# The jobs on q and k between the two edge groups of a pair (graph layer, one core)

### What does this kernel compute?

```python
xn = layernorm(x)
# graph part
sums = segment_sum(xn[src], dst); counts = segment_sum(1, dst)
gnn = (sums / max(counts, 1)) @ W_l.T + xn @ W_r.T + b_r
# mix: q and k normalised per head, y of second order in q.k, with its own normaliser
q, k, v = heads(xn @ Wqkv.T + bqkv)
qn = normalize(q) * scale * temperature;  kn = normalize(k) * scale
y = 0.5 * sum_m (qn.kn_m)^2 v1_m + scale^2 * sum_m (qn.kn_m) v1_m + scale^4 * sum_m v1_m
x = x + gnn + (y[1:] / y[0]) @ Wproj.T + bproj
# feed-forward: each node by its most probable expert
H = gelu(layernorm(x) @ W1 + b1); p = softmax(H @ Wg + bg); e = argmax(p)
x = x + p[e] * (H @ Wd[e] + bd[e])
```

### What was edited?

Every job moves behind the first group's products of its pair, ahead of the wait for the second group. The waits that stood before a job move with it (they are now inside the job's function). The work, its operands and what VectorE and ScalarE do are the same.

```diff
-            def pair(p):
+            def pair(p, job=None):
                 code = codes[p]
                 for g, own in ((2 * p, code), (2 * p + 1, code >> 8)):
                     ...
                     pe.wait_ge(oh_ready, g + 1)
                     pe.wait_ge(steps_ready, g + 1)
                     products(g, first)
+                    if g == 2 * p and job is not None:
+                        job()
...
             def sums():
+                pe.wait_ge(qk_scaled, T)
+                pe.wait_ge(consts_ready, 1)
+                pe.wait_ge(vz_ready, T)
...
             def transposed_qk(j):
+                pe.wait_ge(b7_free, JOB_QKT + j)
...
+            def masked_sums(j):
+                hg, (lo, hi) = halves[j][0], HALF[halves[j][1]]
+                pe.wait_ge(b7_free, JOB_U + j)
+                mm(ps[:, 7, 0:hi - lo], MA[:, hg, :], qT[:, hg, lo:hi], start=True, stop=True).then_inc(b7_full, 1)
+
+            def norms(j):
+                hg, (lo, hi) = halves[j][0], HALF[halves[j][1]]
+                pe.wait_ge(b7_free, JOB_N + j)
+                mm(ps[:, 7, 0:hi - lo], blk[:, :], uq[:, hg, lo:hi], start=True, stop=True).then_inc(b7_full, 1)
+
             for n in range(FIRST // 2):
                 pair(n)
-            pe.wait_ge(qk_scaled, T)
-            pe.wait_ge(consts_ready, 1)
-            pe.wait_ge(vz_ready, T)
-            sums()
-            pair(FIRST // 2 + JOB_M)
+            pair(FIRST // 2 + JOB_M, sums)
             for j in range(T):
-                pe.wait_ge(b7_free, JOB_QKT + j)
-                transposed_qk(j)
-                pair(FIRST // 2 + JOB_QKT + j)
...
+                pair(FIRST // 2 + JOB_QKT + j, partial(transposed_qk, j))
+            for j in range(4):
+                pair(FIRST // 2 + JOB_U + j, partial(masked_sums, j))
+            for j in range(4):
+                pair(FIRST // 2 + JOB_N + j, partial(norms, j))
```

More of the change, by code:

```diff
@@ L1 @@
+from functools import partial
 from contextlib import ExitStack
@@ L1060, in transposed_qk @@
                 ins.then_inc(b7_full, 1)
+            def masked_sums(j):
[6 more added lines that the diff above has]
+                mm(ps[:, 7, 0:hi - lo], blk[:, :], uq[:, hg, lo:hi], start=True, stop=True).then_inc(b7_full, 1)
             for n in range(FIRST // 2):
                 pair(n)
-            pe.wait_ge(qk_scaled, T)
-            pe.wait_ge(consts_ready, 1)
-            pe.wait_ge(vz_ready, T)
-            sums()
-            pair(FIRST // 2 + JOB_M)
-            for j in range(T):
-                pe.wait_ge(b7_free, JOB_QKT + j)
-                transposed_qk(j)
-                pair(FIRST // 2 + JOB_QKT + j)
[L1073 to L1082, removed]
+            pair(FIRST // 2 + JOB_M, sums)
+            for j in range(T):
+                pair(FIRST // 2 + JOB_QKT + j, partial(transposed_qk, j))
[3 more added lines that the diff above has]
+                pair(FIRST // 2 + JOB_N + j, partial(norms, j))
             for b in range(7):
```

### What does the profiler show before the change?

How to read it: one execution, slowest core, us unless ns; L and a number is a source line. 1 busy time by engine, 2 the same in 40 slices (tenths; PEclk the granted TensorE clock), 3 DMA queues, 4 the chain that set the end, 5 groups by cost and what they waited for, 6 DMA issues and landing times.

```text
span 248.6 us, 4705 instructions
## 1 busy us (share of the span) xinstructions
PE 234.3 (94%) x1422; PEld 148.8 (60%) x1423; DVE 146.3 (59%) x415; ACT 145.8 (59%) x224; POOL 31.8 (13%) x64
## 2 busy tenths in 40 slices
PE   7799999999997999999999999998899999999990
PEld 2448676665454553333388886573455578888870
DVE  2999999999999969940144649524600243323320
ACT  3998999999999968899940116433143332333000
POOL 7470000000000029000000000000630000000331
PEclk9999999999999999999999999999999999999999
DMA  6660000000000000399900000130123000000111
GB/s 233 193 220 3 1 3 5 3 3 7 3 3 3 3 3 3 96 423 423 402 12 3 1 0 0 33 134 0 38 73 107 0 1 3 0 1 3 39 34 32
DMA packets 6030, 15.82 MB, mean 64 GB/s; under 512 B 2724, under 2 KB 3783, under 8 KB 4723
## 3 DMA queue, kind: packets, MB, share of 16 engines
q1 hardware_dynamic: 4432, 12.64, 13.8%
q0 software_dynamic: 1280, 1.31, 2.0%
q10 hardware_dynamic: 288, 1.44, 1.4%
HBM read 14.08 MB, written 1.30 MB: 62 GB/s over the span
## 4 chain that ended last, share of the span: by engine, by line
PE 75%; DVE 18%; DMA 2%; ACT 1%; issue 1%; POOL 0%; DVEq 0%; ACTq 0%
PE ps L1283 17%; DVE mem L735 11%; PE ps L1221 7%; PE ps L1103 7%; PE ps L980 7%; PE ps L1267 6%; PE ps L1017 5%; PE ps L1124 5%; PE ps L1183 4%; DVE mem L738 4%; PE ps L1251 3%; PE ps L1172 2%; PE ps L1174 2%; DMA edges_sb<-in_edges 2%; PE ps L1019 1%
## 5 line engine op out<-in xcount | busy, mean ns | idle before, releaser
L529 ACT ACTIVATE mem<-ids_m,half_src 128x628 bf16<-128x628 f16 x97 | 70.6, 813 | 0.0
L1017 PE MATMUL ps<-mem 128*128 128x501 bf16 x177 | 50.2, 374 | 1.7 <-issue 1.5
L735 DVE TENSOR_SCALAR mem<-node_ids,dst_f 128x628 bf16<-128x628 f16 x157 | 51.6, 383 | 0.0
L1283 PE MATMUL ps<-mem 128*125 x192 | 41.6, 379 | 0.0
L1283 PEld LDWEIGHTS ps<-mem 128*125 128x125 f32 x192 | 36.0, 188 | 5.4
L1019 PE MATMUL ps<-mem 128*128 128x126 bf16 x177 | 38.7, 219 | 0.0
L629 ACT ACTIVATE qk_sb<-ps,sc_col 125x626 f32<-125x626 f32 (+1 forms) x40 | 28.6, 778 | 3.7 <-PE ps L1103 3.7
L1017 PEld LDWEIGHTS ps<-mem 128*128 x177 | 17.3, 98 | 21.6 <-issue 3.9
L738 DVE TENSOR_SCALAR mem<-ids_m,src_f 128x628 bf16<-128x628 f16 x60 | 23.1, 386 | 0.0
L678 ACT COPY mem<-mem 128x1000 f32 x8 | 8.2, 1030 | 19.8 <-PE ps L1283 19.8
L1103 PE MATMUL ps<-mem 32*125 32x313 f32 (+1 forms) x160 | 19.1, 472 | 0.2 <-DVE mem L808 0.2
(11 more groups left out here) (204 smaller groups left out, 279.4 us busy)
## 6 DMA issues: line engine op xcount, KB each, us to landing
mem<-in_wd SPq DMA_DIRECT2D x8, 1024.0 KB, 13.1
w_sb<-in_w SPq DMA_DIRECT2D x1, 1024.0 KB, 8.6
vz<-in_bd SPq DMA_DIRECT2D x1, 1000.0 KB
wqkv_sb<-in_w_qkv ACTq DMA_DIRECT2D x1, 768.0 KB, 6.1
x_all<-in_x ACTq DMA_DIRECT2D x1, 640.0 KB, 4.7
row<-rows_sorted SPq DMA_DIRECT2D x1, 579.7 KB
wlr_sb<-in_w_lr SPq DMA_DIRECT2D x1, 512.0 KB, 5.4
bqk_all<-in_b_qk SPq DMA_DIRECT2D x1, 256.0 KB, 4.6
```

The lines of the kernel that those rows point to most:

```text
L529: ins = nc.scalar.activation(oh[:, g % OHB, 0, j, :], ids_m1[:, :], ACT.Sign, bias=half_src[:, g * GC + j:g * GC + j + 1])
L735: ins = nc.vector.tensor_scalar(oh[:, g % OHB, 1, j, :], node_ids[:, :], dst_f[:, col:col + 1], None, ALU.is_equal)
L1017: mm(psf[:, bass.ds(tile * BANK, TW + 1)], node_of, oh[:, buf, 0, j, 0:TW + 1], start=False, stop=False, skip_group_check=True)
L1283: ins = mm(ps[0:TP, 4 + n % EB, 0:C], hT_step[:, n % EB, k, :], wd_sb[:, bass.ds(e, 1), k, :], start=(k == 0), stop=(k == KH - 1))
```

### How fast was the old version?

| | |
|---|---|
| median of 3 runs | 250.19 us |
| profiled execution | 250.31 us, its span 248.6 us |
| TensorE matmul busy | 234.3 us (94%) |
| VectorE busy | 146.3 us (59%) |
| ScalarE busy | 145.8 us (59%) |
| granted TensorE clock | 0.998 of full |
| edge stage | about 28 to 91 us |

### Did it help?

Change in run time: +0.91%.

The changed kernel takes 252.49 us (median of 4 runs, 252.39 to 252.86) against 250.23 us for the kernel before (4 runs), 2.26 us more; the ratio is 1.0091, with a 95% interval of 1.0079 to 1.0104. The direction was as forecast, but the size lies above the range of 251.2 to 252.2 us.

What follows compares the result with a forecast made beforehand. The prediction held the edge stage bound by VectorE's compares until about 75 us, with ScalarE also almost without a gap; sums 1.35 us late would end the stage 1.5 us later: 250.19 + 1.5 = 251.7 us, range 251.2 to 252.2.

Steps and rivals of the forecast that it cites:

- The sums come about 1.35 us later and VectorE waits for them: Edge stage start: five chunks before the sums make them end near 38.15, VectorE going on at 38.2, not 36.84: +1.35 us.
- ScalarE shifts by the same 1.35 us at the first transposes, and no more: Edge stage: ScalarE, already waiting 0.28 us for the first transposes, gets them 1.35 us later and shifts as much.
- The other jobs have slack: Edge stage: jobs besides the sums and first transposes have slack; some fall into TensorE's gaps, with no gain there.
- Group 30 starts at about 89.95: End of edge stage: group 30 ready at about 89.5, its products starting at about 89.95; before, ready 88.14, started 89.08.
- Then five chunks, the job and two chunks, 2.55 us: Behind group 30's start: 1.35 + 0.65 + 0.55 us, last chunk ending at about 92.5, 1.5 us later than 90.97.
- The way to the other side: Edge stage: TensorE's lag, two half-microsecond waits and gaps absorb most delay; 250.2 us or slightly less; within 0.06, faster 0.03.

### Why the direction was right and the size too small

The main cause: with the jobs in the middle ScalarE stands idle for 2.35 us at its copies of the first two transpose jobs (before 0.28 us), so it has filled group 30, the last but one, at 90.59 us instead of 87.98, and that group's products, the last norms job and everything behind them wait for it. The kernel took 252.49 us against 250.23. ScalarE has no slack in this stage in which to win time back: from 48 to 58 us it is busy without a gap. VectorE, which now waits 1.83 us for the sums, is done with group 30 only 0.65 us ahead of ScalarE, so not all of the 2.26 us is ScalarE's: with the sums alone in the middle the loss ran through VectorE and was 1.49 us, with the transposes alone in the middle it ran through ScalarE and was 1.26 us. The Trainium skill ("Perfetto Trace Analysis", section "Tensor Engine Instruction (MATMUL, LD_WEIGHTS)") says that ScalarE, VectorE and GpSimd take their instructions strictly in order. The trace agrees: the six fills behind the copy at 41.79 start only after it, 1.70 us of idle time notwithstanding.

| jobs in the middle | ScalarE idle before its last full fill, us | over the kernel before, us |
|---|---|---|
| none (before) | 0.28 | 0 |
| all (the change) | 2.35 | +2.26 |
| all but the sums | 1.54 | +1.71 |
| all but the transposes | 2.29 | +2.30 |
| all but the norms | 2.37 | +2.22 |
| the transposes alone | 1.54 | +1.26 |
| the sums alone | 0.91 | +1.49 |

Only in the last row is the loss far larger than ScalarE's idle time: there VectorE's wait for the sums (1.83 us) delays the stage, and TensorE trails behind VectorE. VectorE has filled group 30 at 89.59, ScalarE at 88.82, and the products start at 90.53, behind the norms job, waiting for neither. In the row without the sums the idle time is from the fastest of four runs, which lost 1.20 us; 1.71 is the median.

- **The sums come about 1.35 us later and VectorE waits for them: right, somewhat small.** VectorE went on at 38.63 instead of 36.84. Of these 1.79 us the five chunks are 1.36, the later start of this run's edge stage 0.23 (its first products start at 29.02 us, in the run before at 28.79), and a gap of about 0.2 us ahead of the pair's first group the rest. The sums alone in the middle cost 1.49 us.
- **ScalarE shifts by the same 1.35 us at the first transposes, and no more: this step failed.** The first wait was as forecast (1.70 instead of 0.28 us, 1.42 more). The second was missed: the second transposes came late too, for 0.65 us more. The delay of ScalarE's last full fill was 90.59 - 87.98 - 0.23 = 2.38 us, not 1.35: 2.07 us of it are the two waits, the rest a start of ScalarE's own rows that was 0.1 us later still, and two gaps of about 0.1 us. The second wait comes from the sums: with them put back it is gone. The likely way is that with VectorE late TensorE has no backlog at group 7 (it starts at 41.77, 0.47 us after VectorE's last row of it), and gaps of 0.55 and 0.45 us between starts open behind it, ahead of the second transposes.
- **The other jobs have slack: wrong for the second transposes, as said, and true of the norms only as ScalarE was late already.** With the transposes put back ScalarE waited 0.42 and 1.24 us at the first two norms jobs. Since two chains of jobs lead to ScalarE, taking away one of them gave back nothing (252.47 us). The norms put back alone gave nothing either (252.38 us): ahead of group 30 the last of them waits for ScalarE's copy of the one before, which is just as late. The masked sums made VectorE wait 0.40 us once the sums were on time.
- **Group 30 starts at about 89.95: the mis-sized term of the sum.** It started at 91.07, or 90.84 with the run's offset taken off, 0.9 us later, which is the missing 0.76 us (2.26 measured, 1.5 forecast) within what these traces resolve. It had been timed from VectorE (forecast 89.5, measured 89.94); the engine that ended the wait was ScalarE (87.98 + 1.35 = 89.33 by the forecast's shift, measured 90.59).
- **Then five chunks, the job and two chunks, 2.55 us: right.** From 91.07 to the closing row at 93.55 it was 2.48 us, the job 0.58 of it (0.65 in the sum, 0.62 before). Nothing behind the stage won the delay back: the next stage's copies start 2.59 us later, and the run's span is 251.1 - 248.6 = 2.5 us longer.
- **The way to the other side, TensorE's lag absorbing the late start, did not occur.** The lag before group 30 (ready at 88.14, started at 89.08) was used up, as the forecast's sum had it, and the fills came later than that lag was long.

What stays open: the share of the masked sums was not measured by itself, the gaps behind the second wait were not tested, and of the four runs with the sums put back one, the profiled one, was 0.4 to 0.65 us faster than the others, for which no cause was found. The 1.7 us of that kernel are thus known to about 0.4 us.

### What carries over to other kernels?

Where an engine without slack waits for a job's result, look for room to put the job ahead of the work that is already there, however short that wait is now: here five chunks put before it (1.36 us) made VectorE's wait 1.46 us longer and ScalarE's first one 1.42 us. Where two producers feed one consumer and both are full, count the delay of each to the end of the stage; the one with the smaller wait in the profile (ScalarE's 0.28 us here, against VectorE's 0.37) can become the last. And with parallel chains, judge a cause by moving each one alone from the good kernel as well as by putting each one back in the bad one: here the transposes alone cost 1.26 us, and putting them back alone won 0.02.

### What did the runs show of the hardware?

- **At branches TensorE's gaps were largest where it had caught up with its producers.** The branches are TensorE's tests of whether a group reaches into a second node tile. In the kernel before, the fifteen chunks of groups 6 and 7 with the pass over a second node tile start every 0.27 us, across the branches. In the changed kernel, where group 7 was waited for, the second tile's first chunk starts 0.55 us after the one ahead of it and the next pair's first chunk 0.45 us after the closing matmul:

```profile
42.86 0.37 PE L1018 MATMUL ps<-mem 128*128 128x501 bf16 x1
43.41 0.37 PE L1018 MATMUL ps<-mem 128*128 128x501 bf16 x1
...
44.78 0.17 PE L1048 MATMUL ps<-zeros 125*128 125x2 bf16 x1
45.23 0.37 PE L1018 MATMUL ps<-mem 128*128 128x501 bf16 x1 [0.28 <-DVE mem L739]
```

  Both producers had finished group 8 well before 45.23 (VectorE at 43.35), so the name in the bracket isn't the cause. The waits view fits: it puts 3.9 us of the weight loads' idle time at L1017 down to issue before, and 8.0 at the same line, now L1018, after:

```profile
PEld ps L1018 <- issue: 8.0, 17, 0.9
```

  That it is the branch's own time, which a backlog otherwise hides, is inferred from these gaps and wasn't tested by itself. It isn't the whole account: in the changed kernel 0.22 us also lie between the closing matmul at 34.56 and group 4's first chunk at 34.78, though VectorE had finished that group at 32.70 and ScalarE earlier.
- **A recorded duration can grow without the engine getting slower.** VectorE's compares (L735, then L736) read 383 ns on average before and 412 ns after (0.46 us near the end), yet one still starts every 0.29 us, and a group still takes 2.05 us.
- **The last releaser named in a bracket can be a later instruction of the same semaphore.** At group 30 of the changed kernel it named VectorE, whose latest row was of group 31. From the last row of the engine that filled group 30 last, the first product starts 0.48 us later in three of these kernels (ScalarE) and 0.51 us in a fourth (VectorE), and this lag tells the true releaser apart.
